# A vision transformer block on eight cores: the position bias added to the scores in PSUM

## The diff under test

The scores are no longer copied to SBUF: additions and maximum work on the PSUM bank, and the exponential reads the bank and writes the probabilities to SBUF. The bank is taken again only when the exponential is done. The probabilities are transposed one turn after their unit instead of two, and the values follow at two instead of three. The row maximum of e = 0 is taken ahead of the additions of e = 1. The FFN's 12 hidden tiles go to 12 turns, one in each, instead of 11. From the third pair on the short products use FC and GATE, between two hidden tiles, instead of the score banks. The diff, cut:

```diff
-PROBT_LAG, VALUE_LAG = 2, 3
+PROBT_LAG, VALUE_LAG = 1, 2
-TILES_FROM, SECOND_LAG, TWO_TILES = GATES_AT + 1, 2, 4
-TILES_AT = {TILES_FROM + n: tuple(i for i in range(RT) if i - (i >= TWO_TILES) == n) for n in range(RT - 1)}
+TILES_FROM, SECOND_LAG = GATES_AT + 1, 2
+TILES_AT = {TILES_FROM + i: (i,) for i in range(RT)}
...
         def coming_banks(p):
-            return Y if p < IDLE_FROM else SCORE
+            return Y if p < IDLE_FROM else (FC, GATE) if p < PAIRS else SCORE
...
         def chain_banks(f):
-            return (FC, GATE) if f + 1 < IDLE_FROM else SCORE
+            return (FC, GATE) if f + 1 < PAIRS else SCORE
...
-            def scores_out(U):
-                for e in range(2):
-                    act.wait_ge(scores_ready, 2 * U + e + 1)
-                    if e == 0 and U >= PROB_BUFS:
-                        act.wait_ge(probst_ready, 2 * (U - PROB_BUFS + 1))
-                    nc.scalar.copy(probs[:, U % PROB_BUFS, e].rearrange("q i t -> q (i t)"),
-                                   bank[SCORE[e]][0:HALF, 0:PT]).then_inc(scores_in, 1)
             def exponentials(U, e):
                 act.wait_ge(max_ready, 2 * U + e + 1)
+                if e == 0 and U >= PROB_BUFS:
+                    act.wait_ge(probst_ready, 2 * (U - PROB_BUFS + 1))
                 for half in range(2):
                     last = nc.scalar.activation(
-                        probs[:, U % PROB_BUFS, e, half, :], probs[:, U % PROB_BUFS, e, half, :], ACT.Exp,
+                        probs[:, U % PROB_BUFS, e, half, :], bank[SCORE[e]][0:HALF, half * TOKENS:(half + 1) * TOKENS], ACT.Exp,
...
             def bias(U, e):
-                sc = probs[:, U % PROB_BUFS, e]
-                dve.wait_ge(scores_in, done + 1)
+                dve.wait_ge(scores_ready, done + 1)
...
+                        sc = bank[SCORE[e]][0:HALF, half * TOKENS + lo:half * TOKENS + hi]
                         nc.vector.scalar_tensor_tensor(
-                            out=sc[:, half, lo:hi], in0=masks[:, half, m, lo:hi],
-                            scalar=diff[:, 2 * img + half, at:at + 1], in1=sc[:, half, lo:hi],
+                            out=sc, in0=masks[:, half, m, lo:hi],
+                            scalar=diff[:, 2 * img + half, at:at + 1], in1=sc,
                             op0=ALU.mult, op1=ALU.add).then_inc(biased, 1)
...
             def scores(U, e):
                 if U:
-                    pe.wait_ge(scores_in, 2 * U + e - 1)
+                    pe.wait_ge(probs_ready, 2 * U + e - 1)
...
+            def tile_taken(f, i):
+                n = RT * f + i
+                if by_vector(f, i):
+                    hidden_done(pe, n)
+                else:
+                    pe.wait_ge(r_ready, relus(f, i + 1))
+                pe.wait_ge(gate_in, n + 1)
...
                 if has_short_products(S):
-                    pe.wait_ge(scores_in, 2 * min(S + 2, ALL_UNITS))
+                    if p == PAIRS:
+                        pe.wait_ge(probs_ready, 2 * ALL_UNITS)
+                        short_results_taken(S - 1)
+                    else:
+                        for tile in planned(TILES_AT, S):
+                            tile_taken(*tile)
...
             for S in range(SLOTS):      # TensorE's turns
-                scores_banks_free(S - 1)
                 if S + 1 < ALL_UNITS:
                     scores(S + 1, 0)
-                    scores(S + 1, 1)
...
                     probs_transposed(S - PROBT_LAG, 0)
+                if p < PAIRS:
+                    short_results_taken(S - 1)
+                for tile in planned(TILES_AT, S):
                     tile_products(*tile)
                 if S in PATCHES_AT:
                     patch_products(*PATCHES_AT[S])
+                if S + 1 < ALL_UNITS:
+                    scores(S + 1, 1)
+                if 0 <= S - PROBT_LAG < ALL_UNITS:
+                    probs_transposed(S - PROBT_LAG, 1)
                 short_products(S)
                 for tile in planned(SECOND_AT, S):
                     second_product(*tile)
-                if 0 <= S - PROBT_LAG < ALL_UNITS:
-                    probs_transposed(S - PROBT_LAG, 1)
```

More of the change, by code:

```diff
@@ L74 @@
 QK_FIRST_AT, SELECTORS_AT, PATCHES_FROM = (0, 1), (1, 2), 3
-EARLY_RESULTS = (6,)
 PATCHES_AT = {PATCHES_FROM + TILES * (n - 2) + t: (n, t) for n in range(2, PAIRS) for t in range(TILES)}
@@ L132, in spread_out @@
         f, i = f - 1, RT - 1
-    return UNITS * (f + 1) + TILES_FROM + i - (i >= TWO_TILES) > ALL_UNITS + VALUE_LAG
+    return UNITS * (f + 1) + TILES_FROM + i > ALL_UNITS + VALUE_LAG
 def by_vector(f, i):
@@ L272, in vit_kernel @@
         v_ready, v_raw_in, v_high_in, v_in = sem("v_ready"), sem("v_raw_in"), sem("v_high_in"), sem("v_in")
-        scores_ready, scores_in, biased, max_ready, probs_ready = (
-            sem("scores_ready"), sem("scores_in"), sem("biased"), sem("max_ready"), sem("probs_ready"))
+        scores_ready, biased, max_ready, probs_ready = (
+            sem("scores_ready"), sem("biased"), sem("max_ready"), sem("probs_ready"))
         probst_ready, probst_in, probs_high_ready, probs_low_ready = (
@@ L499, in _ @@
                 f, q = p - 1, p + 1
-                now = planned(TILES_AT, S)
                 if 0 <= S - PROBT_LAG < ALL_UNITS:
                     low_probs(S - PROBT_LAG, 0)
-                for tile in now[:1]:
+                for tile in planned(TILES_AT, S):
                     gated_square(*tile)
@@ L506, in _ @@
                     low_probs(S - PROBT_LAG, 1)
-                for tile in now[1:]:
-                    gated_square(*tile)
                 if S < HT:
@@ L644, in _ @@
             h_raw(1, 1)
-            scores_out(0)
             for S in range(SLOTS):
@@ L655, in outputs @@
                         o_out(U)
-                if S + 1 < ALL_UNITS:
-                    scores_out(S + 1)
+                if S in QK_FIRST_AT:
+                    qk_high(*qk_due(S)[0])
+                if S < ALL_UNITS:
+                    exponentials(S, 0)
                 if 0 <= S - PROBT_LAG < ALL_UNITS:
                     probst_out(S - PROBT_LAG, 0)
[L661 to L664, removed]
+                for tile in planned(TILES_AT, S):
                     tile_out(*tile)
@@ L668, in _ @@
                     outputs()
+                if S < ALL_UNITS:
+                    exponentials(S, 1)
                 if chain and s == ROUTE_AT:
@@ L675, in _ @@
                 for pair, g in qk_due(S):
-                    qk_high(pair, g)
+                    if pair:
+                        qk_high(pair, g)
                 if chain and s == INV_T_AT:
@@ L693, in _ @@
                     shared_out(f)
-                if 0 <= S - 1 < ALL_UNITS:
-                    exponentials(S - 1, 1)
                 if 0 <= S - PROBT_LAG < ALL_UNITS:
                     probst_out(S - PROBT_LAG, 1)
-                for tile in tiles[1:]:
-                    tile_out(*tile)
                 if S in H_RAW_AT:
@@ L815, in row_max @@
                 dve.wait_ge(biased, 12 * U + 6 * e + 6)
-                nc.vector.tensor_reduce(neg_max[:, U % PROB_BUFS, e, :], probs[:, U % PROB_BUFS, e], AX.X, ALU.max,
+                if U >= PROB_BUFS:
+                    dve.wait_ge(probs_ready, 2 * (U - PROB_BUFS) + e + 1)
+                nc.vector.tensor_reduce(neg_max[:, U % PROB_BUFS, e, :],
+                                        bank[SCORE[e]][0:HALF, 0:PT].rearrange("q (i t) -> q i t", i=2), AX.X, ALU.max,
                                         negate=True).then_inc(max_ready, 1)
@@ L944, in _ @@
                     bias(S, 0)
+                    row_max(S, 0)
                 if s == Y_AT % UNITS and 0 <= p - 1 - Y_AT // UNITS < PAIRS:
@@ L965, in short_results @@
                         x2t_stacks(f)
-                if S in QK_FIRST_AT or s in EARLY_RESULTS:
+                if S in QK_FIRST_AT:
                     short_results()
@@ L970, in _ @@
                     bias(S, 1)
-                    row_max(S, 0)
                     row_max(S, 1)
@@ L975, in _ @@
                         gated_square(*tile)
-                if S not in QK_FIRST_AT and s not in EARLY_RESULTS:
+                if S not in QK_FIRST_AT:
                     short_results()
@@ L1210, in gates_transposed @@
                     pe.wait_ge(shared_relu, SHARED)
+                if IDLE_FROM <= f + 1 and f + 2 < PAIRS:
+                    pe.wait_ge(v_high_in, 2 * (f + 2) + 1)
                 for t in range(TILES):
@@ L1263, in second_product, with short_results_taken @@
                         last.then_inc(hid_used, 1)
-            def scores_banks_free(S):
+            def tile_taken(f, i):
[5 more added lines that the diff above has]
+                pe.wait_ge(gate_in, n + 1)
+            def short_results_taken(S):
                 p, s = divmod(S, UNITS)
@@ L1365, in _ @@
                     probs_transposed(S - PROBT_LAG, 0)
-                tiles = planned(TILES_AT, S)
```

(8 more changed lines are left out.)

## The computation

```python
h = patches(x) @ W.T + b                       # 196 tokens of 192 channels for each image
# attention, 12 heads of 16 channels
q, k, v = split(layernorm(h) @ qkv_w.T)        # q scaled
attn = q @ k.T
lookup = q @ rpe_w
bias = take_along_axis(lookup, rp_bucket)      # by the distance of two tokens
h = h + (softmax(attn + bias) @ v) @ proj_w.T + proj_b
# FFN: a shared expert, and 2 of 8 experts for each token
xf = layernorm(h)
scores = sigmoid(xf @ router_w.T)
y_e = square(relu(xf @ w1[e])) @ w2[e]
h = h + shared(xf) + sum(combine[e] * y_e)
```

## Baseline

| | before |
|---|---|
| time, median of 3 runs | 546.87 us (543.66 to 549.45) |
| profiled execution, its time as the span of the slowest core | 548.2 us (cores 526.6 to 548.2 us) |
| TensorE matmul busy | 474.7 us (87%) |
| VectorE busy | 408.3 us (74%) |
| ScalarE busy | 270.6 us (49%) |
| GpSimd busy | 266.6 us (49%) |
| bias additions (L808) | 576, 247.0 us, 500 ns in the mean |
| copies of the scores to SBUF (L580) | 96, 42.2 us |
| row maxima (L816) | 96, 48.8 us |
| exponentials (L588) | 192, 87.6 us |

### Profiler output for the unedited kernel

The page is one execution under the profiler, slowest core; times in us unless marked ns, Lnnn a source line. Parts: engine busy times, 40 slices in busy tenths (PEclk is TensorE's granted clock), DMA queues, the critical chain, the costliest instruction groups (busy, mean ns, idle before and its releaser), DMA issues.

```text
span 548.2 us, 7981 instructions; the slowest of 8 cores (526.6 to 548.2 us)
## 1 busy us (share of the span) xinstructions
PE 474.7 (87%) x2578; PEld 381.7 (70%) x2578; DVE 408.3 (74%) x1028; ACT 270.6 (49%) x853; POOL 266.6 (49%) x291
## 2 busy tenths in 40 slices
PE   8794967977875999997989989979968799998997
PEld 6663856855764777785968767858857578775776
DVE  1549999999999997849599998494899981533122
ACT  0146655776573664464466765454646554121111
POOL 4223866565463453364483655363756267331121
PEclk9895978985585655596988995877979599986799
DMA  7950100000000000000000000000000000000000
GB/s 227 306 204 1 45 23 23 2 1 0 1 2 0 1 1 1 0 1 1 2 1 0 2 2 22 1 1 2 0 1 1 2 22 1 1 0 23 0 1 23
DMA packets 6638, 13.00 MB, mean 24 GB/s; under 512 B 1324, under 2 KB 3472, under 8 KB 6340
## 3 DMA queue, kind: packets, MB, share of 16 engines
q1 hardware_dynamic: 6596, 12.49, 7.5%
HBM read 11.28 MB, written 1.20 MB: 23 GB/s over the span
## 4 chain that ended last, share of the span: by engine, by line
DVE 46%; PE 45%; ACT 2%; issue 2%; SPq 2%; DMA 2%; POOL 1%; DVEq 0%; ACTq 0%
DVE probs L808 30%; PE bank L1035 15%; PE bank L1257 12%; DVE neg_max L816 4%; PE bank L1139 3%; PE bank L1121 3%; DVE xn L751 3%; PE bank L1234 3%; PE bank L1171 2%; DMA x<-in_x 2%; PE bank L1104 2%; PE bank L1049 1%; SPq L377 1%; DVE stats L727 1%; PE bank L1105 1%
## 5 line engine op out<-in xcount | busy, mean ns | idle before, releaser
L808 DVE SCALAR_TENSOR_TENSOR probs<-masks,v_raw,probs 98x140 f32<-98x140 uint8 (+2 forms) x576 | 247.0, 500 | 4.5 <-ACT probs L580 4.4
L490 POOL TENSOR_TENSOR probs_tl<-probs_t,probs_th 98x392 fp32r<-98x392 f32 x96 | 101.2, 1056 | 27.8 <-ACT probs_t L605 23.9
L486 POOL TENSOR_TENSOR probs_th<-probs_t,one 98x392 fp32r<-98x392 f32 x48 | 45.9, 957 | 138.1 <-ACT probs_t L605 138.1
L1257 PE MATMUL bank<-w_out,hid 128*98 128x192 f32 (+1 forms) x448 | 103.5, 388 | 0.0
L588 ACT ACTIVATE probs<-probs,neg_max 98x196 f32<-98x196 f32 x192 | 87.6, 470 | 22.9 <-DVE neg_max L816 22.9
L1257 PEld LDWEIGHTS bank<-w_out,hid 128*98 128x98 f32 (+1 forms) x448 | 83.8, 198 | 12.7 <-issue 9.5
L1035 PE MATMUL bank<-x2t,w_fc 128*128 128x392 f32 (+1 forms) x280 | 86.8, 428 | 0.0
L1121 PE MATMUL bank<-ident,probs 98*98 98x98 f32 x384 | 61.3, 292 | 10.3 <-ACT probs_t L605 7.5
L1139 PE MATMUL bank<-probs_th,v 98*128 98x196 f32 x192 | 58.7, 333 | 13.0 <-ACT o L613 13.0
L1035 PEld LDWEIGHTS bank<-x2t,w_fc 128*128 128x128 f32 (+1 forms) x280 | 55.0, 214 | 19.6 <-issue 19.1
L605 ACT COPY probs_t<-bank 98x392 f32<-98x392 f32 x96 | 47.6, 496 | 39.7 <-PE bank L1121 39.6
(11 more groups left out here) (109 smaller groups left out, 660.7 us busy)
## 6 DMA issues: line engine op xcount, KB each, us to landing
x<-in_x SPq DMA_DIRECT2D x16, 294.0 KB, 7.4
hid<-in_w_fc SPq DMA_DIRECT2D x1, 1792.0 KB, 13.6
w_out<-in_w_out SPq DMA_DIRECT2D x1, 1344.0 KB
out<-x SPq DMA_DIRECT2D x4, 294.0 KB
probs<-in_w_qk SPq DMA_DIRECT2D x1, 768.0 KB, 8.1
w_tok<-in_w_tok SPq DMA_DIRECT2D x1, 576.0 KB, 4.2
h<-in_selectors SPq DMA_DIRECT2D x2, 168.0 KB
w_proj<-in_w_proj SPq DMA_DIRECT2D x1, 288.0 KB
```

What stands on the lines that cost most here:

```text
L486: pool.tensor_tensor(probs_th[:, U % 2, jt, :], probs_t[:, jt, :], one[:].to_broadcast([HALF, PT]), ALU.mult).then_inc(probs_high_ready, 1)
L490: pool.tensor_tensor(probs_tl[:, U % 2, jt, :], probs_t[:, jt, :], plain(probs_th[:, U % 2, jt, :]), ALU.subtract).then_inc(probs_low_read ...
L808: nc.vector.scalar_tensor_tensor(out=sc[:, half, lo:hi], in0=masks[:, half, m, lo:hi], scalar=diff[:, 2 * img + half, at:at + 1], in1=sc[: ...
L1257: last = nc.tensor.matmul(bank[Y[b]][0:HALF, (t % 2) * C:(t % 2 + 1) * C], tile[:, t * HALF:(t + 1) * HALF], w_out[0:rows, j, :], start=Fa ...
```

## Timing with the edit

New time over old: 1.374, so slower.

The changed kernel takes 752.86 us (751.18 to 753.12) against 548.16 us for the kernel before in the same runs: a ratio of 1.374, with a 95% interval of 1.366 to 1.382. It is slower by 205 us.

What follows compares the result with a forecast made beforehand. VectorE and TensorE share the end of the chain of waits, and TensorE takes over as the limit. Sum: 547 - 53 (additions) + 10 (hidden-tile waits) + 8 (TensorE limit) = 512 us, range 484 to 538.

Steps and rivals of the forecast that it cites:

- The additions get cheaper in PSUM, about 340 ns each: VectorE's bias additions in the attention units: the tail goes in PSUM, about 340 ns for one, 32% less.
- That saves 53 us: The cheaper bias additions, 30% of the chain (164 of 548.2 us), take 53 us off it.
- The loop of the held bank hides behind the other bank's additions: Attention units: a score bank is held until the exponential has read it; with two banks alternating, that loop should be hidden.
- The waits for hidden tiles cost 10 us: Later pairs: TensorE waits for the tile's results ahead of each short product, 19 units at 0.5 us, 10 us back.
- TensorE, better fed, is granted more clock: TensorE, granted 0.66 to 0.82 between 100 and 400 us, may be granted more; the last stretch shows 0.87.
- The 8 us that the prediction put down for TensorE as the limit: TensorE takes over as the limit, busy 81 to 94% between 100 and 400 us; another 8 us lost.
- The other side, at 560 us: Held score and shared FFN banks chain three engines, about 1 us per unit, additions 450 ns; slower by over 1%: 0.08.

## Afterwards

### Why the prediction was wrong

The forecast was 512 us, faster; measured were 752.86 us, 37% slower. The main cause is that the two score banks are held until the exponential has read them. With the copies to SBUF back and the bank free behind the copy the kernel took 642.8 us; with that kernel's one wait set so that the bank is held until the exponential, 806.3 us. The hold alone is 163 us.

- **The additions get cheaper in PSUM, about 340 ns each.** Right: 337 ns in the mean of the 576 durations, 371 ns at worst, where it was 500 ns and up to 1932 ns with both tensor operands in SBUF. In the kernel before, all 150 additions of over 400 ns ran, by the trace, while GpSimd was busy, and none of the 319 that met no GpSimd work took that long; in the changed kernel 227 additions met GpSimd work and none took over 371 ns. The Trainium skill says the same in "SBUF — State Buffer", section "Who interferes with whom": a VectorE instruction with two SBUF inputs contends with a GpSimd instruction that reads SBUF, and one with at most one SBUF input, outside VectorE's two-port modes, does not contend. The two traces agree with it.
- **That saves 53 us.** The change as a whole lost 205 us, but this part can be told apart: with the bank held in both kernels, additions in PSUM without copies took 752.9 us against 806.3 us with copies, 53 us less. That includes the copies dropped, and was measured under the hold, not on the path of the kernel before; so that it came out at the forecast's 53 is luck, and says nothing of what the path of the kernel before would have gained.
- **The loop of the held bank hides behind the other bank's additions.** This is the step that failed. It priced the loop at nothing, with no reason but that two banks alternate, so that one bank's loop runs beside the other's additions. But each engine runs its program in order, and other work lies in between: the additions of a unit stand behind the short results that VectorE takes from TensorE, the exponential stands behind ScalarE's copies of other tiles, and TensorE's next score products stand ahead of all the rest of its turn. In the kernel before, the copy let TensorE run a unit ahead of VectorE, and its products waited 0.4 us for ScalarE. With the bank held they waited 152.9 us for the exponential, in 73 gaps of up to 7.3 us.
- **Also missed: the hold drags the exponential forward.** A bank that is to be free for the next unit needs the exponential in the turn of its additions, where ScalarE waits for the maximum with other copies behind it. In a kernel with the copies to SBUF back and the banks free behind them, running the exponential a turn later, with the next unit's copies ahead of it, took the time from 646.8 to 583.4 us, 63 us.
- **The waits for hidden tiles cost 10 us.** The 0.5 us for each of 19 came from no row (the program has 18 such turns). In the changed kernel TensorE's list of waits has no such wait ahead of a short product. With copies, free banks and the late exponential it has 12, 16.6 us in all, the longest 4.1 us. What stays in that kernel is 583.4 against 549.1 us, 34 us for the shared FFN banks, the 12 turns, the split score products and the other moves in the engines' order together. Most of it falls in the third pair, the first one with shared banks: 138.1 us there against 117.8 us in the kernel before. How the 34 us are shared out stays open, for none of these was run alone.
- **Not in the sum: the score products of a unit's two heads are issued apart.** Side by side the eight took 0.63 us; apart, the four of one head alone took 0.61 us at the full clock. In the kernel with copies, free banks and the late exponential they kept TensorE busy for 69.7 us against 36.4 us in the kernel before, 33 us more, which is of the size of the 34 us that stay.
- **TensorE, better fed, is granted more clock.** The opposite came: it was fed in bursts, and the clock over the span fell from 0.795 to 0.687. The same 2578 matmuls took 580.4 us instead of 474.7. So of the 203.1 us between the two traces 97.4 are gaps and 105.7 are longer busy time. By the ratio of the clocks (474.7 x 0.795 / 0.687 = 549 us) some 75 us of the busy time are the clock, an estimate; the rest is of the size of what the split score products add. The 8 us that the prediction put down for TensorE as the limit came from no row. The Trainium skill, "TensorE: Matmul & The Clock Gate", section "HAM oscillation — how this bites in real kernels", describes a kernel whose waits for data between bursts bring the clock down again and again. The trace agrees, though its waits are for another engine: 0.53 was granted between 200 and 300 us, where TensorE is busy 62 of 100 us.
- **The other side, at 560 us.** It named the right mechanism, the held banks chaining three engines, but took it for about 1 us per unit, with a chance of 0.08 of being slower at all. Hold and early exponential came to 163 + 63 = 226 us over 48 units, 4.7 us each.

Along the kernels that were run, each differing from the next by one step, the loss is: from 548 us, 34 us for the rest of the schedule, 63 for the early exponential, 163 for the hold, and 53 back for PSUM additions without copies. The 755 us that this makes, against 753 measured, are no check of their own: the steps must add up, but for the lags, whose step was 4 us (646.8 to 642.8). In another order the steps could have other sizes.

### What to carry to other kernels

A copy out of PSUM that looks like waste can be what frees the bank, and so lets TensorE run a unit ahead of the engines behind it. Before it is dropped, write down for each bank who takes it last, and follow the ring from there through each engine's program order, with all the work that stands between: a ring over three in-order engines costs what is in the way on each, not the sum of its own operations. When the trace of a kernel shows no full engine and one wait that is nearly all of TensorE's idle time, the answer lies in what releases that wait, and the gaps can bring down the clock for the work between them, here by an estimated 75 us on top of 97 us of gaps. And before products that ran side by side are moved apart in TensorE's program, look in the trace whether they overlapped: here that took 33 us more of TensorE's time.

### What the runs showed of the hardware

- An addition on a PSUM tile in place was as fast as one on SBUF at its fastest (305 against 302 ns, medians 333 and 330 ns), reading and writing the bank. The maximum was slightly slower from PSUM (567 against 547 ns in the median), the exponential faster (436 against 470 ns).
- Score products of two heads, whose keys lie in different rows, overlapped where one head's were issued right behind the other's: eight took 0.63 us, as long as four of one head alone (0.61 us).
- All 150 additions with two SBUF operands that took over 400 ns ran beside GpSimd work, and none of 227 additions with one operand in PSUM that did so took over 371 ns.
- Matmuls of one shape fell into two groups by the granted clock: of the 384 transposes of the probabilities, those that began at the full clock had a median of 248 ns, those at half of it 370 ns in the kernel before and 369 ns in the changed one. At half the clock were 122 of them before and 246 after, which moved the median of all from 248 to 369 ns.

The last point rests on this row of the changed kernel, one tile's instructions (ns min/median/max), against a median of 248 ns before:

```profile
L1109 PE MATMUL bank<-ident,probs x384: 245/369/401, 50.7 to 655.9; 98*98 98x98 f32 x192
```
